# A four-layer graph kernel: passes over 440 edge tiles for 448, and edge positions on VectorE alone

**Profiler page.** The page is one execution under the profiler, slowest core; times in us unless marked ns, Lnnn a source line. Parts: engine busy times, 40 slices in busy tenths (PEclk is TensorE's granted clock), DMA queues, the critical chain, the costliest instruction groups (busy, mean ns, idle before and its releaser), DMA issues.

```text
span 3747.1 us, 53736 instructions
## 1 busy us (share of the span) xinstructions
PE 2859.3 (76%) x10760; PEld 1801.4 (48%) x10762; DVE 2199.0 (59%) x7181; ACT 680.3 (18%) x1768; POOL 1693.2 (45%) x2011
## 2 busy tenths in 40 slices
PE   1067777757778777777688887877777999998998
PEld 0043343435546444444467776643333666445654
DVE  5866666634443688888788888767776000652002
ACT  0022222200013222222100000015552000452000
POOL 0757777754420577777577777500000222002443
PEclk6588888889989888888686767657887999999999
DMA  3034422246641344443433333403332445003887
GB/s 96 32 84 112 110 101 101 101 127 202 197 126 48 88 106 107 106 107 106 72 103 103 103 104 105 78 0 121 126 127 92 140 138 146 11 1 119 273 266 232
DMA packets 317535, 423.27 MB, mean 113 GB/s; under 512 B 182658, under 2 KB 227936, under 8 KB 317062
## 3 DMA queue, kind: packets, MB, share of 16 engines
q0 software_dynamic: 105264, 324.88, 29.0%
q1 hardware_dynamic: 208072, 92.62, 9.5%
q10 hardware_dynamic: 3982, 3.24, 0.3%
HBM read 312.03 MB, written 112.79 MB: 113 GB/s over the span
## 4 chain that ended last, share of the span: by engine, by line
PE 28%; DVE 14%; issue 5%; POOL 4%; DMA 4%; ACT 3%; DVEq 1%; ACTq 0%; POOLq 0%
PE PSA L869 15%; PE PSA L993 5%; POOL G L467 4%; DVE S L1561 3%; PE PSA L1048 2%; DMA G<-tab_k,srci 2%; DMA G<-tab_v,srci 2%; DVE S L1562 2%; PE PSA L994 1%; PE PSA L1050 1%; DVE acc L1285 1%; ACT L760 1%; DVE work L1489 1%; PE PSA L947 1%; DVE stats L1290 1%
## 5 line engine op out<-in xcount | busy, mean ns | idle before, releaser
L485 POOL DMA_DIRECT2D G<-tab_A x375 | 201.5, 538 | 1095.7 <-PE PSA L869 629.9
L467 POOL DMA_INDIRECT G<-tab_k,srci x448 | 426.1, 951 | 297.1 <-DMA tab_v<-KV 160.9
L449 POOL DMA_INDIRECT tab_m<-G,posi x448 | 437.0, 975 | 176.1 <-issue 89.4
L467 POOL DMA_INDIRECT G<-tab_v,srci x448 | 435.6, 972 | 164.5 <-issue 87.1
L887 PE MATMUL PSA<-ident,oh 128*128 128x128 f32 x896 | 306.0, 342 | 225.6 <-DVE oh L1274 222.1
L993 PE MATMUL PSA<-work,oh 128*128 128x256 f32 x896 | 417.6, 560 | 39.5 <-DVE work L1489 26.7
L624 ACT COPY ohT<-PSA 128x128 f32<-128x128 f32 x896 | 237.5, 265 | 1056.2 <-PE PSA L887 1027.0
L1274 DVE TENSOR_SCALAR oh<-iota_f,dstl 128x128 f32<-128x128 f32 x1344 | 418.9, 312 | 6.5 <-DVE near L1410 0.5
L947 PE MATMUL PSA<-Q,ohT 128*128 x896 | 359.1, 492 | 17.9 <-ACT ohT L624 11.3
L896 PE MATMUL PSA<-X,ohT 128*128 x896 | 342.5, 473 | 38.4 <-ACT ohT L624 20.0
L887 PEld LDWEIGHTS PSA<-ident,oh 128*128 128x128 f32 x896 | 142.4, 159 | 459.5 <-DVE oh L1274 436.8
(11 more groups left out here) (326 smaller groups left out, 4124.2 us busy)
## 6 DMA issues: line engine op xcount, KB each, us to landing
G<-tab_A POOLq DMA_DIRECT2D x375, 320.0 KB
tab_A<-G SPq DMA_DIRECT2D x125, 320.0 KB, 2.1
G<-tab_m SPq DMA_DIRECT2D x224, 129.0 KB, 2.6
G<-tab_m POOLq DMA_DIRECT2D x224, 129.0 KB
WT<-tab_m SPq DMA_DIRECT2D x544, 1.0 KB
rec<-tab_rec SPq DMA_DIRECT2D x448, 6.5 KB
tab_m<-G,posi POOLq DMA_INDIRECT x448
G<-tab_k,srci POOLq DMA_INDIRECT x448
```

What stands on the lines that cost most here:

```text
L449: pool.indirect_dma_start(tab_m[0:E, :], bass.IndirectOffsetOnAxis(ap=posi[:, t:t + 1], axis=0), G[:, t % GR, :MW], None, bounds_check=E - ...
L467: pool.indirect_dma_start(G[:, t % GR, :p.w], None, p.table, bass.IndirectOffsetOnAxis(ap=srci[:, t:t + 1], axis=0)).then_inc(p.rows[t % G ...
```

**Old kernel.**

| What | Value |
|---|---|
| time, median of 3 runs (lowest to highest) | 3745.39 us (3744.38 to 3753.15) |
| the profiled execution's own time | 3748.93 us |
| its span, first to last instruction | 3747.1 us |
| busy share: PE, DVE, ACT, POOL | 76%, 59%, 18%, 45% |
| VectorE instructions, GpSimd instructions | 7181, 2011 |
| mean granted TensorE clock (share of full) | 0.841 |

**Task.**

```python
edge_index = jnp.stack([src, dst])
x = _layernorm(x + _L0_gnn_ref(x, src, dst, edge_weight, W, b))            # segment_sum(w * x[dst]) at src, then W
x = _layernorm(x + _L1_gnn_ref(x, edge_attr_8, Wq, Wk, Wv, Wo, src, dst))  # 8 heads, softmax over the edges of a dst
x = _layernorm(x + _L2_gnn_ref(x, rel, w_ih, w_hh, b_ih, b_hh, src, dst, edge_type_16))  # segment_sum, then a GRU cell
x = _layernorm(x + _L3_gnn_ref(x, edge_index, W1, b1, W2, b2, fc1_w, fc1_b, fc2_w, fc2_b))  # two graph convolutions, two dense
```

**Change tried.** T stays at 448 as the size of the tables. A second number, TT = 440, is the most there can be rounded up to U = 8, and the four passes run over TT tiles. LAST = 8 is how many tiles the last group of 16 then has. Where the steps of the group before the last would have stood behind tile LAST of the last group, they now stand behind the pass: of the three engines this happens on VectorE only, to `group_maxima` of group 26, which stood at tile 9. The scores of the eight columns of tiles that are no longer computed are set to zero. In the position loop, GpSimd's part is gone; a `copy_predicated` on VectorE writes the count into `pos` where the mask is set. The mask has one buffer and is an integer.

```diff
     T = -(-(-(-E // P) + NB - 1) // GRP) * GRP
-    TURNS = T // U
+    TT = -(-(-(-E // P) + NB - 1) // U) * U
+    LAST = TT - (T - GRP)
...
-        mask2 = [junk, G[:, 1:3, :].rearrange("p r n -> p (r n)")[:, 0:EC + 1]]
-        run2 = [run_to, G[:, 3:5, :].rearrange("p r n -> p (r n)")[:, 0:EC + 1]]
-        mult = G[:, 5:7, :].rearrange("p r n -> p (r n)")[:, 0:EC + 1]
+        mask = junk.bitcast(I32)
...
-            for b in range(NB):
-                pool.wait_ge(s_("pos_r"), b + 1)
-                if b > 0:
-                    pool.wait_ge(s_("pos_a"), b)
-                pool.tensor_tensor(mult, run2[b % 2], mask2[b % 2], ALU.mult).then_inc(s_("pos_m"), 1)
-                pool.wait_ge(s_("pos_m"), b + 1)
-                pool.tensor_tensor(pos, pos, mult, ALU.add).then_inc(s_("pos_a"), 1)
-
-            for t in range(T):
+            for t in range(TT):
...
-            with pool.Fori(0, TURNS) as i:
+            with pool.Fori(0, TT // U) as i:
...
             for b in range(NB):
-                if b > 1:
-                    dve.wait_ge(s_("pos_m"), b - 1)
-                dve.tensor_scalar(mask2[b % 2], tile_of, float(b), None, ALU.is_equal).then_inc(s_("pos_e"), 1)
-                dve.wait_ge(s_("pos_e"), b + 1)
-                dve.tensor_tensor_scan(run2[b % 2], ones_t, mask2[b % 2], place[:, b:b + 1], ALU.mult, ALU.add
-                                       ).then_inc(s_("pos_r"), 1)
-            dve.wait_ge(s_("pos_a"), NB)
+                link(dve.tensor_scalar(mask, tile_of, float(b), None, ALU.is_equal))
+                link(dve.tensor_tensor_scan(run_to, ones_t, mask, place[:, b:b + 1], ALU.mult, ALU.add))
+                link(dve.copy_predicated(pos, mask, run_to))
             dve.tensor_copy(recs[:, :, R_POS], pos).then_inc(recs_done, 1)
...
+            link2.put(dve.memset(S[:, TT * H:T * H], 0.0))
...
-            piped(T, (4, onehot(s_("keys_1h"))), (1, product), (0, score), (0, keys_groups), size=GRP)
+            piped(TT, (4, onehot(s_("keys_1h"))), (1, product), (0, score), (0, keys_groups), size=GRP)
+            if LAST <= 9:
+                group_maxima(GROUPS - 2)
             group_scores(GROUPS - 1)
             group_maxima(GROUPS - 1)
...
-            piped(T, (6, onehot(s_("vals_1h"))), (2, weigh), (0, add_up(pv, WW)), (0, vals_groups), size=GRP)
+            piped(TT, (6, onehot(s_("vals_1h"))), (2, weigh), (0, add_up(pv, WW)), (0, vals_groups), size=GRP)
```

More of the change, by code:

```diff
@@ L144, in gnn_kernel @@
     T = -(-(-(-E // P) + NB - 1) // GRP) * GRP
-    TURNS = T // U
+    TT = -(-(-(-E // P) + NB - 1) // U) * U
+    LAST = TT - (T - GRP)
+    assert 0 < LAST <= GRP and T - TT < CH - 16
     NG = NB // GT
@@ L391, in gnn_kernel @@
                 if p is not p0 or r % 2:
-                    landed[r] += 16 * (T // p.ring)
+                    landed[r] += 16 * len(range(r, TT, p.ring))
         ab_in, in_base = ROWS[0:NA], landed[0:NA]
-        b_out, out_base = taken, 16 * (T // U)
+        b_out, out_base = taken, 16 * (TT // U)
         def wait_old(eng, sem_, count):
@@ L455, in _ @@
             for r in range(GR):
-                pool.wait_ge(pm.rows[r], 16 * (T // GR))
-            with pool.Fori(0, TURNS) as i:
+                pool.wait_ge(pm.rows[r], 16 * len(range(r, TT, GR)))
+            with pool.Fori(0, TT // U) as i:
                 first = loaded(ET.Pool, as_row[1], Step(i * U, 0), E)
@@ L472, in _ @@
             gathers(pv, tabs, 16 * 2 * NB)
-            pool.wait_ge(pv.added, T + PR)
+            pool.wait_ge(pv.added, TT + PR)
             pool.iota(iota_w, [[1, GW]], base=0, channel_multiplier=0).then_inc(s_("b_iota"), 1)
@@ L543, in _ @@
             for r in range(GR):
-                sp.wait_ge(pm.rows[r], 16 * (T // GR))
-            with sp.Fori(0, TURNS) as i:
+                sp.wait_ge(pm.rows[r], 16 * len(range(r, TT, GR)))
+            with sp.Fori(0, TT // U) as i:
                 first = loaded(ET.SP, as_row[1], Step(i * U, 0), E)
@@ L629, in _ @@
             act.sem_inc(s_("send_ohTc"), 2)
-            staged(act, T, U, (0, turned("send")))
+            staged(act, TT, U, (0, turned("send")))
             def clear(k):
                 return act.mul(PS[4 + k % SLOTS][:, 0:D], iota_f[:, 0:D], 0.0)
-            act.wait_ge(pm.added, T + PR)
+            act.wait_ge(pm.added, TT + PR)
             for k in range(SLOTS):
@@ L680, in _ @@
             turn_keys = turned("keys")
-            piped(T, (0, lambda t, r, turn: turn_keys(t, r % U, t // U)), (0, keys_groups), size=GRP)
+            piped(TT, (0, lambda t, r, turn: turn_keys(t, r % U, t // U)), (0, keys_groups), size=GRP)
+            if LAST <= 6:
+                scores_turned(GROUPS - 2)
             scores_turned(GROUPS - 1)
@@ L962, in _ @@
             pe.sem_inc(s_("keys_sel"), U)
-            piped(T, (1, lambda t, r, turn: turn_keys(t, r % U, t // U)), (0, pick_queries), (0, keys_groups), size=GRP)
+            piped(TT, (1, lambda t, r, turn: turn_keys(t, r % U, t // U)), (0, pick_queries), (0, keys_groups), size=GRP)
+            if LAST <= 4:
+                turn_scores(GROUPS - 2)
             turn_scores(GROUPS - 1)
@@ L997, in _ @@
             turn_shares(0)
-            piped(T, (0, sum_values), size=GRP)
+            piped(TT, (0, sum_values), size=GRP)
             def n2_wo(b, r, turn):
@@ L1013, in _ @@
             pe.wait_ge(s_("n2_y"), NB)
-            pe.wait_ge(pv.added, T + PR)
+            pe.wait_ge(pv.added, TT + PR)
             for b in range(NB):
@@ L1320, in _ @@
             link(dve.tensor_scalar(tz3[:, :, 1], tz3[:, :, 1], 512 * 4, None, ALU.add))
-            link(dve.memset(tile_end[:, NB - 1:NB], T))
+            link(dve.memset(tile_end[:, NB - 1:NB], TT))
             dve.sem_inc(s_("take_tab"), 1)
@@ L1499, in _ @@
             softmax(0)
-            piped(T, (6, onehot(s_("vals_1h"))), (2, weigh), (0, add_up(pv, WW)), (0, vals_groups), size=GRP)
-            dve.wait_ge(pv.added, T + PR)
+            piped(TT, (6, onehot(s_("vals_1h"))), (2, weigh), (0, add_up(pv, WW)), (0, vals_groups), size=GRP)
+            dve.wait_ge(pv.added, TT + PR)
             def n2_divide(b, r, turn):
```

10 lines of the change are left out of this document (5 added, 5 removed).

**Outcome.** The edit saved 1.8% of the run time.

| | before | change |
|---|---|---|
| time, median (lowest to highest), 4 runs each | 3746.43 us (3744.38 to 3753.15) | 3682.34 us (3677.08 to 3685.17) |
| ratio, 95% interval | | 0.9824 (0.9807 to 0.9841) |
| the profiled execution's own time and span | 3748.93, 3747.1 us | 3685.17, 3683.5 us |
| VectorE, GpSimd instructions | 7181, 2011 | 7127, 1933 |

The change is faster by 1.76%, 64.1 us between the medians; 3685 us were forecast. A second set of five runs of the change gave 3680.5 us beside 3745.78, a ratio of 0.9822 (0.9809 to 0.9836).

What follows compares the result with a forecast made beforehand. No engine was taken to bound the whole, so stages were priced singly: 21.1 + 10.2 + 5.4 + 11.1 + 12.7 = 60.5 us off the profiled 3748.9 gives 3688.4, and 3685 us at the runs' median; range 3670 to 3703.

Steps and rivals of the forecast that it cites:

- position loop: Loop at the start: without GpSimd, 25 steps of 2.13 us take 53.2 us for 74.3, giving back 21.1 us.
- pass 1, first to last scatter: Scatters of the first pass: GpSimd issues all along, so eight tiles fewer give 10.2 us.
- pass 2: Products of the second pass: eight tiles fewer at 0.67 us each give 5.4 us.
- pass 3, first gather to pass 4's first: Third pass: last product 12.97 us earlier, less 1.89 us for maxima left without cover; net 11.1 us.
- pass 4, first to last weighting: Fourth pass: the last weighting comes 12.7 us earlier, the distance between the weightings of tiles 439 and 447.
- The rival in which the long durations stay: Start loop: mask 1.16 and scan 1.82 us belong to the instructions; loop 91.3 us, total 3723 us; chance 0.09.
- the predicated copy: VectorE's new instruction in the start loop, priced like a two-input instruction at 0.58 us, bounds 0.38 and 1.08.
- the maxima of group 26: VectorE, end of the third pass: they come behind the last reduction with no cover left, costing 1.89 us.
- The rival in which the padding was hidden: Passes: their ends are not delayed by the last tiles, only the loop gives; 3724 us; chance 0.04.
- The positions that were to show the steps: Changed profile, ends of the four passes: earlier by 31 us, 37 us, 50 us and some 60 us.
- the prediction's own sign of being wrong: Stages the change does not touch: wrong if one changes its length by more than some us.
- the slower rival: Products with the adjacency matrix: TensorE's lower clock level for half the stage gives 3832 us; chance 0.02.

Runs made afterwards that it cites:

- experiments 9 and 11: The kernel before, without an edit, profiled a second and a third time; 3742.68 and 3748.69 us, one execution each.
- experiment 10: The changed kernel, without an edit, profiled a second time; 3680.5 us over five runs.
- experiment 3: Against the changed kernel, the maxima of each group moved from tile 9 to tile 5 of the next group; 3673.76 us, ratio 0.9823 to the kernel before.
- experiment 5: Against the changed kernel, 50 unused GpSimd multiplications reading two SBUF tensors were added beside the position loop; 3713.93 us, one execution.
- experiment 6: Against the changed kernel, 50 unused GpSimd memsets, which only write SBUF, were added beside the position loop; 3672.7 us, one execution.
- experiment 2: Against the changed kernel, the old position loop with GpSimd's part and two buffers put back, passes over 440 tiles; 3699.92 us, ratio 0.989 to the kernel before.
- experiment 1: Against the changed kernel, the passes put back to 448 tiles, the new position loop kept; 3718.4 us, ratio 0.9939 to the kernel before.
- experiment 7: Against the changed kernel, padded rows take their partition's number as source instead of row 0; 3668.42 us, ratio 0.9798 to the kernel before.

**Why the prediction was right.**

Forecast were 3685 us; 3682.34 came. The lengths below are the means of the three traces of before (the first, experiments 9 and 11) and the two of the change (the first, experiment 10).

| term | forecast | measured |
|---|---|---|
| position loop | -21.1 | 74.3 to 54.65: -19.7 |
| pass 1, first to last scatter | -10.2 | 572.5 to 562.7: -9.8 |
| pass 2 | -5.4 | 297.2 to 297.45: +0.25 (over all kernels, 296.8 to 291.35: -5.4) |
| pass 3, first gather to pass 4's first | -11.1 | 578.7 to 567.5: -11.3 |
| pass 4, first to last weighting | -12.7 | 567.0 to 555.35: -11.7 |
| sum | -60.5 | -52.2 (with pass 2 over all kernels: -57.9) |

The lines of passes 1, 3 and 4 in the first traces (first and last start), before and then the change, whose gathers stand at experiment 3:

```profile
L449 POOL DMA_INDIRECT tab_m<-G,posi x448: 967/972/1265, 211.7 to 784.0; - x150
L467 POOL DMA_INDIRECT G<-tab_k,srci x448: 942/946/1098, 1247.6 to 1809.1; - x150
L467 POOL DMA_INDIRECT G<-tab_v,srci x448: 942/946/1607, 1826.2 to 2409.2; - x150
L1489 DVE TENSOR_TENSOR work<-G,gru x448: 407/417/501, 1855.1 to 2420.0; 128x256 f32<-128x256 f32 x150
...
L441 POOL DMA_INDIRECT tab_m<-G,posi x440: 972/976/1243, 189.8 to 752.4; - x147
L1484 DVE TENSOR_TENSOR work<-G,gru x440: 408/418/487, 1811.5 to 2364.6; 128x256 f32<-128x256 f32 x147
```

Four of the five terms came within 1.4 us of their price, by the mechanism that was given for them. That the total came within 3 us is in part luck: in these five traces pass 2 gave nothing of its 5.4 us, and stages that the change does not touch gave more than that, as the last two paragraphs of this section tell.

**The loop.** The mechanism held: each mask and scan has the duration of the first step of before, 0.38 and 1.08 us, and experiments 5 and 6 show why. The rival in which the long durations stay falls; experiment 5 makes them come back. One term was mis-sized: the predicated copy was priced at 0.58 us, from two-input instructions, and takes 0.62; 25 x 0.04 us are 1.0 of the 1.4 us that the loop is longer than forecast. The rule that was cited, of the Trainium skill (SBUF — State Buffer, section "Who interferes with whom"), agrees for the scan and the copy, which have two inputs in SBUF: they stretch beside GpSimd's reads and not beside its writes. For the mask it agrees as far as it was tested. Beside reads the mask took 1.09 us; the section also says that in a two-port mode whichever of the two comes first blocks the other, and in experiment 6 the fills that began during a mask were the ones that stretched, from 0.44 to 0.62 us and more. A fill well ahead of a mask did not occur, so whether it would hold the mask up is not shown.

Two readings behind this term were loose, without harm. The row that was taken for the integer mask, L1209, is a minimum on one partition and not a comparison; the mask took 0.376 us all the same. And of the 25 old steps, 24 have a long scan, but only 23 a long mask: the second mask took 0.35 us, having begun before GpSimd's first instruction.

**Passes 1, 3 and 4.** Pass 1's pace, 1.28 us a scatter, is still the pace of the last issue, so all eight tiles count. In pass 3 the time from the first gather to the last fell from 561.6 to 551.5 us, GpSimd's pace, and the lag from the last gather to the last product from 11.2 to 8.15, which is the extra that was read from the distance of the products of tiles 439 and 447; the maxima of group 26 then cost 1.95 us for the 1.89 forecast, and the time to pass 4's first gather rose from 6.0 to 7.8 us. The rival in which the padding was hidden falls by experiment 2, which has the passes' gain alone, 41.2 us for the 39.4 forecast. Pass 4's shortfall of 1.0 us is less than its scatter between executions, 4.4 us.

**Pass 2.** The positions that were to show the steps came out 5 to 6 us short from here on: pass 2's last product 31.4 us earlier for 37 forecast, pass 3's last product 44.4 for 50 (1820.26 less 1775.90), pass 4's last weighting 55.3 for 60. The shortfall is this one stage, which took 299.4 us in this execution. Its window in the first trace of before and in that of the change (columns as in the earlier trace rows):

```profile
790.26:1091.09 300.83, 234.39 (x896) 155.40 (x896) 137.92 (x448) 18.99 (x50) 118.80 (x221) 0.99 0.68 196
759.04:1059.71 300.67, 237.28 (x880) 159.40 (x880) 136.47 (x440) 18.99 (x50) 116.94 (x217) 0.96 0.66 193
```

TensorE is busy for longer on 880 products than on 896, at a mean granted clock of 0.96 for 0.99. From first to last product, the eight traces with 440 tiles stand in the order of their clock: 0.95 (299.4 us), 0.97 (295.5, 294.9 and 291.6), 0.98 (288.5, 287.3 and 287.3) and 0.99 (286.3). The four with 448 tiles, at 0.98 or 0.99, show no such order. What lowers the clock in some executions was not tried. The prediction let TensorE's clock move pass 4 and not this pass, whose term rests on the pace of one trace alone. Over all kernels the step is about what was forecast, with a wide interval, and its agreement to the tenth is chance; in the two traces of the change itself it is not there.

**What the sum leaves.** The medians fell by 64.1 us and the spans of the five traces by 61.5 in the mean, 9.3 more than the terms in these traces. Most of that lies where the change does nothing: 4.9 us in the last products with the adjacency matrix, 2.1 in the stretch in front of them, 1.1 in the first products. The windows of the last products in the first trace of before:

```profile
3420.10:3726.60 306.50, 301.87 (x1189) 189.27 (x1190) 27.61 (x86) 8.37 (x12) 131.12 (x244) 0.99 0.82 268
```

and of the change:

```profile
3360.80:3663.20 302.40, 298.28 (x1190) 187.12 (x1190) 27.60 (x86) 8.37 (x12) 131.39 (x244) 1.00 0.84 272
```

With the old loop it took 306.5, 307.0, 306.8 and, in experiment 2, 306.6 us; with the new one 301.4 to 304.6 in nine traces. The granted clock stands beside it, 0.98 or 0.99 and 0.99 or 1.00, and TensorE is busy for some 3.6 us less. Two short stretches hold that difference, the first 5 us and the 15 us from 145 us on; in before:

```profile
3420.10:3425.10 5.00, 5.00 (x16) 4.00 (x17) 0.00 (x0) 0.00 (x0) 0.54 (x1) 0.52 0.20 44
3565.10:3580.10 15.00, 12.57 (x51) 8.45 (x51) 1.38 (x3) 0.83 (x1) 3.76 (x7) 0.89 0.63 203
```

and in the change:

```profile
3360.80:3365.80 5.00, 5.00 (x20) 3.77 (x21) 0.00 (x0) 0.00 (x0) 0.57 (x2) 0.77 0.18 55
3505.80:3520.80 15.00, 12.58 (x58) 7.59 (x57) 1.38 (x3) 0.83 (x1) 4.87 (x10) 1.00 0.62 200
```

In the same busy time the change gets 4 and 7 matmuls more done, at 0.25 us each (298.28 us for 1190) some 3 us (an estimate). The first stretch has a clock of 0.52 or 0.53, nearly all of it at the lower level, in the four traces with the old loop, and 0.71 to 0.77 in the nine with the new one. The second has 0.77 or 0.89 in the four and in experiment 1, which has the new loop over 448 tiles, and 1.00 in the other eight. So the gain here comes through TensorE's clock. Why the loop at the start should decide it stays open; it is not the loop's length, since experiment 5, whose loop lasts 87.1 us, has 0.77 and 1.00 as well. By the prediction's own sign of being wrong, an untouched stage that moves by more than some us, this is the weak spot: 4.9 us is on the border of it. The move has the opposite sign of the slower rival, which put the lower clock into the first of these products: there the change's clock is 0.97, and the length 291.6 and 291.3 us (change, experiment 10) for 294.9, 289.6 and 293.0 before.

**What to carry to other kernels.**

A loop shared between VectorE and GpSimd can be slower than VectorE alone: where the first step of such a loop is faster than all later ones, take the first step's durations as those of a loop without the neighbour, and price the handed-over work against the difference. Padding costs what the stage costs at its end and not its share of the bytes; look at how its transfers land, since here they landed two to four times later than real ones, the later the more of them were ahead. A stage that scatters by more than its term has to be measured over several executions before its term is called wrong, or right.

**What the runs showed that was not expected.**

- A gather whose 128 rows are one and the same row costs the transfer engines some 1.45 us, one of different rows 0.46 (an estimate from experiment 7). Issued every 1.25 us, the first kind queues up and lands after as much as 10.64 us, the second after 2.3 to 2.4. Giving the padding different rows is worth some 10 us in this kernel.
- GpSimd's fills run beside VectorE's scan and predicated copy without making them longer, where GpSimd's products add 0.67 to 0.72 us to these and to the mask (experiments 5 and 6). A fill that begins during a mask takes 0.62 to 0.68 us for 0.44.
- A predicated copy of 128x416 takes 0.62 us, 0.04 more than a two-input instruction of that size was estimated at.
- The same program's pass 2 takes from 294 to 300 us, and the last products shift by 4 to 5 us between two kernels that do the same work there, these in step with the granted clock. Why the clock differs stays open.
